# Nine folded spectra groups made by GpSimd, and a 3x3 convolution with its taps in pairs

## The chip, the cores and the metric

The kernel runs on one core of one Trainium2 chip. The metric is the device time of one execution in microseconds (us); lower is better. The engines are TensorE (PE for its matmuls, PEld for its weight loads), VectorE (DVE), ScalarE (ACT), GpSimd (POOL) and SyncE (SP), which issues most of the DMAs.

## The reference

Six blocks run one after the other on an image x of shape (2, 64, 32, 32): neighbourhood attention, a frequency-domain dynamic convolution, gated attention, a spectral filter bank, cosine attention and a recurrent layer. Only the second block changes. Cut to what matters, with `att` the softmaxed gate over 32 kernels:

```python
x = _gn(x)                                                   # group norm, per batch element
att = softmax(sigmoid(x.mean(axis=(2, 3)) @ ksm_w.T), axis=1)          # (2, 32)
agg = einsum('bk,koihwc->boihwc', att, dft_weight)           # (32, 64, 64, 3, 3, 2) summed over k
cw = agg[..., 0] + 1j * agg[..., 1]
kernels = clip(ifft2(cw, axes=(-2, -1), norm='ortho').real, -10.0, 10.0)   # 3x3 taps for each batch element
out = conv_general_dilated(x, kernels, padding=1, feature_group_count=b)   # each image with its own taps
out = (out + bias) * fbm_scale
```

For each pair of channels there are nine complex spectra values, that is 18 real numbers ("groups" below), and only the real part of the inverse transform is kept.

## The kernel before, in words

Tiles have 128 partitions, mostly 2 batch elements x 64 channels, and 1024 columns (the image). Each engine has its own instruction stream, written out by hand; streams wait for each other by counting semaphores, named S("...") in the code. An engine works strictly in the order of its stream, and so does SP with its DMAs.

**The first block** (called l0) ends with the running image `st`, which VectorE completes (lines 1533 to 1535, semaphore st = 1). Its last transposed scores are TensorE's (line 635, semaphore l0_t, two counts for each of 16 groups); after them nothing reads q0 and k0, the tiles of its queries and keys. VectorE's stream in its tail holds reciprocals (L1498), products (L1500) and the residual (L1508).

**The spectra** lie in DRAM as 16 chunks (j) of 576 KB, two of the 32 kernels on the two partition halves, 64 input channels each, and 18 x 64 columns. SP loads them into a ring of four (L511): the first four early in block 1, then the 4.5 MB of `mraw` for a later block (L514, waiting for st = 1), then one chunk for each that TensorE is done with (l1_agg).

**The gate.** VectorE takes group statistics, makes `pooled`, writes the normalized image into the padded `xpad` (L1542, after GpSimd's memset of it, l1_zero), and then the softmax gate with ScalarE (L1546 to L1553) and `attw`, the gate on a diagonal, in three pieces (L1556).

**The aggregation.** For each chunk TensorE runs three f32 matmuls of 384 columns (L718) that sum over the kernels into three PSUM banks, one for each of the three values of the last frequency axis. An f32 matmul is two records in the trace.

**Meanwhile** VectorE, behind `attw` in its stream, works on the later block's weights (L1560 to L1596): gates, `mraw` scaled and summed (L1580, L1582), split into two parts together with ScalarE.

**The transform.** ScalarE copies two of the PSUM banks to SBUF (L1206, L1207); VectorE runs the two three-point transforms (L1603 to L1618) and writes the clipped taps on block diagonals `kd`, one 128x128 matrix for each of nine taps (L1622, semaphore l1_taps).

**The convolution.** TensorE runs for each half of the image nine f32 matmuls of 128x128 on 512 columns (L726), each on `xpad` shifted by one tap. VectorE adds bias, scale and residual for each half (L1626, L1627), and a layer norm follows (L734 onwards).

**GpSimd** in this stretch runs memsets only (L553 to L556, after st = 1).

## Time and profile before

| | |
|---|---|
| median of 3 runs | 711.71 us (711.28 to 711.8) |
| the profiled execution | 713.35 us, of which the span of its instructions is 711.5 us |
| busy, of the span | PE 84%, PEld 56%, DVE 52%, ACT 48%, POOL 5% |
| chain that ended last | PE 68%, DVE 17%, ACT 8%, issue 4%, DMA 2% |
| aggregation, L718 | 96 records, 33.9 us busy |
| convolution, L726 | 36 records, 18.6 us busy |

The chain is found from the last instruction backwards: at each step what released it, or what stood before it on its engine. A stretch of the chain on an engine is time that the end depends on. "Granted clock" is the share of TensorE's full clock (2.4 GHz) that it was given in a stretch; 0.50 is 1.2 GHz.

### The profile page before, as it was taken

Reading aid. Unit: us, or ns where it says so; the run is one execution under the profiler, and the core shown is the slowest. Engines: PE = TensorE matmul, PEld = TensorE weight load, DVE = VectorE, ACT = ScalarE, POOL = GpSimd, SP = SyncE. Lnnn points to the kernel's source line nnn. Section 1 sums busy time; section 2 is a strip of 40 time slices with the busy share of each in tenths; the row PEclk is TensorE's granted clock in tenths of the full one; section 3 lists DMA queues with packets and bytes.
Section 4 is the critical chain, followed back from the end, with each engine's and each line's share of the span. In section 5 each row is a group of like instructions: output and inputs, shape, how many; then the busy total and the mean of one; then the engine's idle time right before and its main releaser. Section 6 shows DMA issues by size and latency. Waiting matters only on the chain.

```text
span 711.5 us, 9335 instructions
## 1 busy us (share of the span) xinstructions
PE 600.9 (84%) x3746; PEld 396.5 (56%) x3746; DVE 368.9 (52%) x674; ACT 341.6 (48%) x512; POOL 34.3 (5%) x38
## 2 busy tenths in 40 slices
PE   2999885795986989998999999999684998994664
PEld 2655443452473444445999999999562433331431
DVE  5556878854237333135633344440447677773526
ACT  4565452210035999962532233330164876773364
POOL 2930001000100000000000000000000000000000
PEclk9999998797958999996899999999878999997667
DMA  8030001880040000000021111210000000000000
GB/s 303 6 134 1 1 2 35 331 283 8 25 150 0 1 0 1 1 1 0 1 60 50 42 59 60 60 30 1 1 1 0 0 1 1 1 1 4 1 0 29
DMA packets 9983, 30.06 MB, mean 42 GB/s; under 512 B 1744, under 2 KB 2512, under 8 KB 9680
## 3 DMA queue, kind: packets, MB, share of 16 engines
q1 hardware_dynamic: 8928, 28.11, 11.6%
q10 hardware_dynamic: 1008, 1.30, 0.6%
q8 instruction: 32, 0.52, 0.3%
q14 instruction: 15, 0.12, 0.1%
HBM read 28.88 MB, written 0.52 MB: 41 GB/s over the span
## 4 chain that ended last, share of the span: by engine, by line
PE 68%; DVE 17%; ACT 8%; issue 4%; DMA 2%; DVEq 0%; ACTq 0%
PE pp L928 9%; PE pp L921 8%; PE pp L989 5%; PE pp L718 4%; PE pp L1016 4%; PE pp L726 3%; PE pp L892 2%; PE pp L893 2%; PE pp L797 2%; DVE q L1810 2%; PE pp L635 2%; PE pp L780 2%; PE pp L614 2%; PE pp L660 2%; PE pp L790 2%
## 5 line engine op out<-in xcount | busy, mean ns | idle before, releaser
L1752 DVE TENSOR_TENSOR wbl<-pp,wbh 128x512 fp32r<-128x512 f32 x64 | 39.8, 683 | 81.5 <-ACT wbh L1299 81.4
L1299 ACT ACTIVATE wbh<-pp 128x512 fp32r<-128x512 f32 x64 | 33.4, 601 | 91.8 <-PE pp L893 91.8
L1342 ACT ACTIVATE p<-pp 128x1024 f32<-128x1024 f32 x64 | 62.1, 1022 | 30.6 <-PE pp L989 30.6
L989 PE MATMUL pp<-q,k 128*128 128x512 f32 x128 | 42.3, 446 | 6.9 <-DVE k L1810 6.7
L570 PE MATMUL pp<-xst,wl 128*128 128x512 f32 x68 | 34.2, 503 | 11.9 <-DVE one L1779 4.3
L989 PEld LDWEIGHTS pp<-q,k 128*128 128x128 f32 x128 | 21.3, 196 | 40.1 <-ACT p L1342 24.7
L928 PE MATMUL pp<-wbh,tzh 128*128 128x256 f32 (+1 forms) x192 | 43.2, 279 | 0.0
L928 PE MATMUL pp<-wbl,tzh 128*128 128x256 f32 (+1 forms) x192 | 43.2, 279 | 0.0
L928 PE MATMUL pp<-wbh,tzl 128*128 128x256 f32 (+1 forms) x192 | 42.4, 275 | 0.0
L1248 ACT ACTIVATE g<-pp 128x1024 f32<-128x1024 f32 (+3 forms) x48 | 36.9, 804 | 7.1 <-PE pp L780 6.8
L1160 ACT ACTIVATE p<-s 128x320 f32<-128x320 f32 (+2 forms) x64 | 24.8, 452 | 32.2 <-DVE s L1492 32.2
L718 PE MATMUL pp<-spec,attw 128*128 128x384 f32 x96 | 33.9, 517 | 4.2 <-DVE attw L1556 3.1
L1823 DVE TENSOR_TENSOR s<-p,p 128x1024 f32<-128x1024 f32 x30 | 35.1, 1220 | 3.1 <-ACT p L1342 2.9
L1479 DVE CUSTOM_DVE_ANT_0 junk<-pp,bias 128x320 f32<-128x320 f32 (+1 forms) x64 | 26.0, 461 | 20.1 <-PE pp L614 20.0
L1712 DVE TENSOR_TENSOR g<-g,cst 128x512 f32<-128x512 f32 x16 | 11.1, 693 | 48.3 <-ACT g L1253 48.3
L892 PE MATMUL pp<-ml,xst 128*128 128x256 f32 x128 | 34.1, 301 | 2.3 <-DVE xst L1457 2.3
L1253 ACT ACTIVATE g<-g 128x2048 f32<-128x2048 f32 (+3 forms) x24 | 35.6, 1485 | 0.8
L1016 PE MATMUL pp<-p,v 128*32 128x512 f32 x256 | 34.1, 604 | 0.0
L893 PE MATMUL pp<-mh,xst 128*128 128x256 f32 x128 | 33.0, 293 | 0.0
L797 PE MATMUL pp<-relp,v2p 128*128 128x512 f32 x64 | 32.5, 610 | 0.0
L1212 ACT ACTIVATE xn<-pp 128x512 f32<-128x512 f32 x8 | 4.8, 597 | 57.0 <-PE pp L734 57.0
L928 PEld LDWEIGHTS pp<-wbh,tzh 128*128 128x128 f32 x192 | 32.0, 190 | 0.0
(332 smaller groups left out, 1308.3 us busy)
## 6 DMA issues: line engine op xcount, KB each, us to landing
spec<-in_spec SPq DMA_DIRECT2D x16, 576.0 KB, 4.7
mraw<-in_mix SPq DMA_DIRECT2D x1, 4480.0 KB, 13.0
tz<-in_phi SPq DMA_DIRECT2D x16, 256.5 KB, 3.7
tz<-in_phi SPq DMA_DIRECT2D x16, 256.0 KB, 3.1
wraw<-in_proj SPq DMA_DIRECT2D x1, 1312.0 KB, 14.4
cst<-in_cst SPq DMA_DIRECT2D x1, 971.5 KB, 11.8
relp<-in_posw SPq DMA_DIRECT2D x1, 960.0 KB, 4.3
mask<-in_mask ACTq DMA_DIRECT2D x1, 736.0 KB, 10.2
```

The lines of the kernel that those rows point to most:

```text
L718: i = mm(fbank[v], attw[:, j, :, :].rearrange("p b c -> p (b c)"), spec[:, j % RING, v * 6 * C:(v + 1) * 6 * C], start=(j == 0), stop=(j = ...
L797: mm(acc2[b][:, a:a + HALF], v2p[:, m * B + b, :, :].rearrange("p h d -> p (h d)"), relp[:, o:o + HALF], start=(m == 0), stop=False, skip_ ...
L892: mm(o, src, ml[:, kc, :, :, :].rearrange("p a k e -> p (a k e)"), start=True, stop=False)
L893: i = mm(o, src, mh[:, kc, :, :, :].rearrange("p a k e -> p (a k e)"), start=False, stop=True)
L921: mm(acc[:, j + d], t[:, 0, d * P:d * P + P], w[:, :, j, :, 0, :], start=(k == 0 and d == 0 and n == 0 and j % 2 == 0), stop=False, skip_g ...
L928: i = mm(acc[:, j + d:z + d, r], t[:, 1, d * P + late:d * P + P + late], w[:, 1 - r, j:z, :, 1, :], start=False, stop=last and n == 2, ski ...
L989: i = mm(ring[p % 2][:, h * HALF:(h + 1) * HALF], k3[:, g, k * P:k * P + P], q3[:, g, a * HALF:(a + 1) * HALF], start=True, stop=True)
L1016: i = mm(pp[2][D3 * h:D3 * h + D3, 0:HALF], v3[:, b, k, D3 * h:D3 * h + D3], p3[(2 * u + h // 2) % P3][:, h % 2 * HALF:h % 2 * HALF + HALF ...
L1248: A_(g2[:, u % 4, :, 0:z - a], pp[1 + u % 2][:, :].rearrange("p (j n) -> p j n", j=2)[:, :, 0:z - a], ACT.Square, scale=float(D2) ** -0.5) ...
L1253: A_(pair2(g2, w), pair2(g2, w), ACT.Silu).then_inc(S("l2_gate"), 1)
L1342: A_(p3[p % P3][:, :], ring[p % 2][:, :], ACT.Exp).then_inc(S("l3_exp"), 1)
L1752: nv.tensor_tensor(wbl[kc % 2][:, n, :, :, :].rearrange("p n a k e -> p (n a k e)"), banks[q % 4], wbh[kc % 2][:, n, :, :, :].bitcast(F32) ...
```

## The change

Two things are rewritten, and the rest follows from them.

**Fold before aggregation.** The real part of the transform needs, of the 18 groups, only nine sums and differences of mirrored frequencies. GpSimd forms them chunk by chunk into `folded` (16 chunks x 9 x 64 columns), two chunks at a time in `fold(n)`: one copy and four tensor_tensor, eight times. `folded` lies at the end of SBUF where q0 and k0 are in the first block, so fold 0 waits for the scores of batch element 0 (l0_t = 16) and fold 4 for those of element 1 (l0_t = 32). SP's ring now follows l1_fold, and the 4.5 MB of `mraw` come behind all 16 chunks. The folds stand ahead of GpSimd's memsets. TensorE then waits for all eight folds and sums the nine groups in two passes, five groups (320 columns) and four (256 columns). ScalarE's two copies go; VectorE's transform is rewritten on the nine groups.

**Taps in pairs.** There are two padded images, one for each batch element: its own 64 partitions hold the image, and the other 64 the same image shifted by one column, which GpSimd copies over (l1_pads). One matmul with 128 rows then applies the taps of columns 0 and 1 of one kernel row (`kw`), and one with 64 rows that of column 2 (`ks`), each with 64 output columns of the array, one batch element on each half. That is 24 matmuls of 512 columns in place of 18. VectorE writes the image in two instructions of 64 partitions.

```diff
         spec = l0("spec", [P, RING, SPEC * C])
         mid = l0.at
-        q0 = l0("q0", [P, B, HEADS // 2, N])
-        k0 = l0("k0", [P, B, HEADS // 2, N])
...
+        end = nc.sbuf_usable_end // 32 * 32
+        top = end - 4 * (KB // 2) * FOLD * C
+        assert l0.at <= top
+        l0 = Map(end - 4 * B * 2 * (HEADS // 2) * N)
+        qk0 = l0("qk0", [P, B, 2, HEADS // 2, N])
+        q0, k0 = qk0[:, :, 0, :, :], qk0[:, :, 1, :, :]
...
-        xpad = l1("xpad", [P, PAD, PAD])
+        xpad = [l1(f"xpad{b}", [P, PAD, PAD]) for b in range(B)]
...
+        l1f = Map(top)
+        assert l1.at <= l1f.at
+        folded = l1f("folded", [P, KB // 2, FOLD, C])
...
                 if j >= RING:
-                    sp.wait_ge(S("l1_agg"), j - RING + 1)
+                    sp.wait_ge(S("l1_fold"), (j - RING) // 2 + 1)
                 sp.dma_start(spec[:, j % RING, :], A["spec"][:, j, :]).then_inc(S(f"ld_spec{j % RING}"), 16)
-                if j == RING - 1:
-                    sp.wait_ge(S("st"), 1)
-                    sp.dma_start(mraw[:, :, :], A["mix"]).then_inc(S("ld_mix"), 16)
+            sp.wait_ge(S("st"), 1)
+            sp.dma_start(mraw[:, :, :], A["mix"]).then_inc(S("ld_mix"), 16)
...
+            def fold(n):
+                if n == 0:
+                    pool.wait_ge(S("l0_t"), 2 * NB)
+                if n == KB // 8:
+                    pool.wait_ge(S("l0_t"), 2 * G0)
+                for j in (2 * n, 2 * n + 1):
+                    pool.wait_ge(S(f"ld_spec{j % RING}"), 16 * (j // RING + 1))
+                x = spec[:, 2 * n % RING:2 * n % RING + 2, :].rearrange("p j (s o) -> p j s o", o=C)
+                y = folded[:, 2 * n:2 * n + 2, :, :]
+                gp = nc.gpsimd
+                gp.tensor_copy(y[:, :, 0, :], x[:, :, 0, :])
+                gp.tensor_tensor(y[:, :, 1:3, :], x[:, :, 1:7:5, :], x[:, :, 2:13:10, :], ALU.add)
+                gp.tensor_tensor(y[:, :, 3:5, :], x[:, :, 7:9, :], x[:, :, 14:12:-1, :], ALU.add)
+                gp.tensor_tensor(y[:, :, 5:7, :], x[:, :, 4:10:5, :], x[:, :, 5:16:10, :], ALU.subtract)
+                gp.tensor_tensor(y[:, :, 7:9, :], x[:, :, 10:12, :], x[:, :, 17:15:-1, :], ALU.subtract).then_inc(S("l1_fold"), 1)
+            for n in range(KB // 4):
+                fold(n)
             pool.wait_ge(S("st"), 1)
-            nc.gpsimd.memset(xpad[:, :, :], 0.0).then_inc(S("l1_zero"), 1)
-            nc.gpsimd.memset(kd[:, :, :], 0.0).then_inc(S("l1_zero"), 1)
+            for b in range(B):
+                nc.gpsimd.memset(xpad[b][:, :, :], 0.0).then_inc(S("l1_zero"), 1)
             nc.gpsimd.memset(arh[:, :, :, :].bitcast(F32), 0.0).then_inc(S("zeros"), 1)
             nc.gpsimd.memset(arl[:, :, :, :].bitcast(F32), 0.0).then_inc(S("zeros"), 1)
+            pool.wait_ge(S("zeros"), 4)
+            pool.wait_ge(S("l1_pad"), B)
+            for b in range(B):
+                r, o = slice(C * b, C * b + C), slice(C - C * b, P - C * b)
+                if b:
+                    pool.wait_ge(S("l1_pads"), b)
+                nc.gpsimd.tensor_copy(xpad[b][o, 1:H + 1, 0:W], xpad[b][r, 1:H + 1, 1:W + 1]).then_inc(S("l1_pads"), 1)
+            pool.wait_ge(S("l1_pads"), B)
...
-            fbank = [pp[0][:, 0:6 * C], pp[0][:, HALF:HALF + 6 * C], pp[1][:, 0:6 * C]]
-            for j in range(KB // 2):
-                for i, (a, _) in enumerate(ATTW):
-                    if j == a:
-                        pe.wait_ge(S("l1_att"), i + 1)
-                pe.wait_ge(S(f"ld_spec{j % RING}"), 16 * (j // RING + 1))
-                for v in range(3):
-                    i = mm(fbank[v], attw[:, j, :, :].rearrange("p b c -> p (b c)"), spec[:, j % RING, v * 6 * C:(v + 1) * 6 * C],
-                           start=(j == 0), stop=(j == KB // 2 - 1))
+            pe.wait_ge(S("l1_fold"), KB // 4)
+            for v, (lo, hi) in enumerate(((0, 5), (5, FOLD))):
+                for j in range(KB // 2):
+                    for i, (a, _) in enumerate(ATTW):
+                        if v == 0 and j == a:
+                            pe.wait_ge(S("l1_att"), i + 1)
+                    i = mm(pp[0][:, v * HALF:v * HALF + (hi - lo) * C], attw[:, j, :, :].rearrange("p b c -> p (b c)"),
+                           folded[:, j, lo:hi, :].rearrange("p s o -> p (s o)"), start=(j == 0), stop=(j == KB // 2 - 1))
                 i.then_inc(S("l1_agg"), 1)
             pe.wait_ge(S("l1_taps"), 1)
-            pe.wait_ge(S("l1_pad"), 1)
+            pe.wait_ge(S("l1_pads"), B)
             for a in range(2):
-                for t in range(TAPS):
-                    dy, dx = divmod(t, 3)
-                    i = mm(pp[2][:, a * HALF:(a + 1) * HALF], kd[:, t, :], xpad[:, a * H // 2 + dy:a * H // 2 + dy + H // 2, dx:dx + W],
-                           start=(t == 0), stop=(t == TAPS - 1))
+                for dy in range(3):
+                    for b in range(B):
+                        mm(pp[2][C * b:C * b + C, a * HALF:(a + 1) * HALF], kw[:, b, dy, :], xpad[b][:, a * H // 2 + dy:a * H // 2 + dy + H // 2, 0:W],
+                           start=(dy == 0), stop=False)
+                for dy in range(3):
+                    for b in range(B):
+                        r = slice(C * b, C * b + C)
+                        i = mm(pp[2][r, a * HALF:(a + 1) * HALF], ks[r, dy, :], xpad[b][r, a * H // 2 + dy:a * H // 2 + dy + H // 2, 2:2 + W],
+                               start=False, stop=(dy == 2))
                 i.then_inc(S("l1_conv"), 1)
...
-            act.wait_ge(S("l1_agg"), KB // 2)
-            A_(f1[:, :], pp[0][:, HALF:HALF + 6 * C], ACT.Copy).then_inc(S("l1_f"), 1)
-            A_(f2[:, :], pp[1][:, 0:6 * C], ACT.Copy).then_inc(S("l1_f"), 1)
...
             dve.wait_ge(S("l1_zero"), 2)
-            nv.tensor_scalar(xpad[:, 1:H + 1, 1:W + 1], st[:, :].rearrange("p (h w) -> p h w", w=W), tiny[:, 8:9], tiny[:, 5:6],
-                             ALU.subtract, ALU.mult).then_inc(S("l1_pad"), 1)
+            for b in range(B):
+                r = slice(C * b, C * b + C)
+                nv.tensor_scalar(xpad[b][r, 1:H + 1, 1:W + 1], st[r, :].rearrange("p (h w) -> p h w", w=W), tiny[r, 8:9], tiny[r, 5:6],
+                                 ALU.subtract, ALU.mult).then_inc(S("l1_pad"), 1)
...
-            v0_ = pp[0][:, 0:6 * C].rearrange("p (c u o) -> p c u o", c=2, u=3)
-            fl = lambda t: t.rearrange("p c u o -> p (c u o)")
-            dve.wait_ge(S("l1_f"), 2)
-            nv.tensor_tensor(fl(fs[:, :, :, :]), f1[:, :], f2[:, :], ALU.add)
-            link(nv.tensor_tensor(fl(fd[:, :, :, :]), f1[:, :], f2[:, :], ALU.subtract))
-            link(nv.tensor_tensor(fe[:, :, :, 0, :], v0_, fs[:, :, :, :], ALU.add))
-            link(nv.scalar_tensor_tensor(out=fs[:, :, :, :], in0=fs[:, :, :, :], scalar=-0.5, in1=v0_, op0=ALU.mult, op1=ALU.add))
-            for y, sg in ((1, 1.0), (2, -1.0)):
-                nv.scalar_tensor_tensor(out=fe[:, 0, :, y, :], in0=fd[:, 1, :, :], scalar=-sg * HS3, in1=fs[:, 0, :, :], op0=ALU.mult, op1=ALU.add)
-                last = nv.scalar_tensor_tensor(out=fe[:, 1, :, y, :], in0=fd[:, 0, :, :], scalar=sg * HS3, in1=fs[:, 1, :, :], op0=ALU.mult, op1=ALU.add)
+            real, imag = pp[0][:, C:5 * C].rearrange("p (s o) -> p s o", o=C), pp[0][:, HALF:HALF + 4 * C].rearrange("p (s o) -> p s o", o=C)
+            def turned(s, da, dy):
+                t = ft[:, s, :, :, :]
+                o = (3 if da < 0 else 0) * C
+                return bass.AP(tensor=t.tensor, offset=t.offset + o, ap=[t.ap[0], [da * C, 3], [dy * C, 3], [1, C]])
+            dve.wait_ge(S("l1_agg"), 1)
+            link(nv.tensor_scalar(fm[:, :, :], real, -0.5, None, ALU.mult))
+            link(nv.tensor_copy(ft[:, :, :, 0, :], bc(real, 2, 2)))
+            dve.wait_ge(S("l1_agg"), 2)
+            for y, sg in ((1, -1.0), (2, 1.0)):
+                for h in range(2):
+                    last = nv.scalar_tensor_tensor(out=ft[:, :, h, y, :], in0=imag, scalar=sg * HS3, in1=fm[:, :, :], op0=ALU.mult, op1=ALU.add)
             link(last)
-            nv.tensor_tensor(fs2[:, :, :], fe[:, 0, 1, :, :], fe[:, 0, 2, :, :], ALU.add)
-            link(nv.tensor_tensor(fd2[:, :, :], fe[:, 1, 1, :, :], fe[:, 1, 2, :, :], ALU.subtract))
-            link(nv.tensor_tensor(fg[:, 0, :, :], fe[:, 0, 0, :, :], fs2[:, :, :], ALU.add))
-            link(nv.scalar_tensor_tensor(out=fs2[:, :, :], in0=fs2[:, :, :], scalar=-0.5, in1=fe[:, 0, 0, :, :], op0=ALU.mult, op1=ALU.add))
-            nv.scalar_tensor_tensor(out=fg[:, 1, :, :], in0=fd2[:, :, :], scalar=-HS3, in1=fs2[:, :, :], op0=ALU.mult, op1=ALU.add)
-            link(nv.scalar_tensor_tensor(out=fg[:, 2, :, :], in0=fd2[:, :, :], scalar=HS3, in1=fs2[:, :, :], op0=ALU.mult, op1=ALU.add))
-            link(nv.tensor_scalar(fg[:, :, :, :], fg[:, :, :, :], 1.0 / 3.0, TAPMAX, ALU.mult, ALU.min))
-            dve.wait_ge(S("l1_zero"), 2)
+            link(nv.tensor_tensor(fu[:, :, :], bc(pp[0][:, 0:C], 1, 3), ft[:, 0, 0, :, :], ALU.add))
+            link(nv.tensor_tensor(fv[:, :, :, :], bc(fu[:, :, :], 2, 3), turned(1, 0, 1), ALU.add))
+            link(nv.tensor_tensor(fg[:, :, :, :], fv[:, :, :, :], turned(2, 1, 1), ALU.add))
+            link(nv.tensor_tensor(fv[:, :, :, :], fg[:, :, :, :], turned(3, -1, 1), ALU.add))
+            link(nv.tensor_scalar(fg[:, :, :, :], fv[:, :, :, :], 1.0 / 3.0, TAPMAX, ALU.mult, ALU.min))
+            nv.tensor_scalar(ks[:, :, :], fg[:, :, 2, :], -TAPMAX, None, ALU.max)
             for b in range(B):
-                r = slice(C * b, C * b + C)
-                last = nv.tensor_scalar(kd[r, :, C * b:C * b + C], fg[r, :, :, :].rearrange("p a y o -> p (a y) o"), -TAPMAX, None, ALU.max)
+                r, o = slice(C * b, C * b + C), slice(C - C * b, P - C * b)
+                nv.tensor_scalar(kw[r, b, :, :], fg[r, :, 0, :], -TAPMAX, None, ALU.max)
+                last = nv.tensor_scalar(kw[o, b, :, :], fg[r, :, 1, :], -TAPMAX, None, ALU.max)
             last.then_inc(S("l1_taps"), 1)
```

## Rows read from the trace of the kernel before

**Rows 1.** The chain that ended last, second block: start us, us, what, record count.
```profile
129.62 12.39 PE pp L718 x30
142.02 6.82 DMA spec<-in_spec
148.89 15.76 PE pp L718 x48
...
173.18 18.57 PE pp L726 x36
```

**Rows 2.** The timeline of VectorE, 125 to 194 us; idle before in brackets.
```profile
125.67 0.81 DVE L1542 TENSOR_SCALAR xpad<-st,tiny 128x1024 f32<-128x1024 f32 x1
...
126.79 0.20 DVE L1546 TENSOR_SCALAR att<-att 128x64 f32<-128x64 f32 x1 [0.31 <-ACT att L1189]
...
154.70 0.62 DVE L1596 TENSOR_TENSOR arl<-mraw,arh 128x192 fp32r<-128x192 f32 x2
...
165.58 0.56 DVE L1603 TENSOR_TENSOR fs<-f,f 128x384 f32<-128x384 f32 x1 [10.26 <-ACT f L1207]
166.05 0.55 DVE L1604 TENSOR_TENSOR fd<-f,f 128x384 f32<-128x384 f32 x1
166.64 0.56 DVE L1605 TENSOR_TENSOR fe<-pp,fs 128x384 f32<-128x384 f32 x1
...
168.10 0.35 DVE L1609 SCALAR_TENSOR_TENSOR fe<-fd,fs 128x192 f32<-128x192 f32 x1
168.36 0.35 DVE L1608 SCALAR_TENSOR_TENSOR fe<-fd,fs 128x192 f32<-128x192 f32 x1
...
171.12 0.46 DVE L1618 TENSOR_SCALAR fg<-fg 128x576 f32<-128x576 f32 x1
171.61 1.51 DVE L1622 TENSOR_SCALAR kd<-fg 64x576 f32<-64x576 f32 x2
...
193.36 0.68 DVE L1634 COPY xc<-pp 128x512 f32<-128x512 f32 x1
```

**Rows 3.** Stretches: from:to, us, busy us (records) by engine, clock, DMA.
```profile
129.60:134.30 4.70, 4.68 (x8) 2.56 (x9) 3.90 (x14) 2.10 (x5) 0.00 (x0) 0.50 0.85 366
134.30:147.80 13.50, 13.50 (x42) 7.71 (x40) 13.01 (x16) 0.00 (x0) 0.00 (x0) 0.99 0.83 257
173.20:178.90 5.70, 5.70 (x7) 2.50 (x8) 0.00 (x0) 0.00 (x0) 0.00 (x0) 0.50 0.00 0
178.90:191.70 12.80, 12.80 (x31) 5.60 (x30) 1.50 (x2) 0.00 (x0) 0.00 (x0) 1.00 0.00 0
325.20:328.80 3.60, 3.60 (x9) 0.83 (x8) 2.19 (x3) 0.69 (x1) 0.00 (x0) 0.50 0.00 0
```

**Rows 4.** Groups by line and shape, TensorE, 32 and 64 output columns: busy us, mean ns.
```profile
L1016 PE MATMUL pp<-p,v 128*32 128x512 f32 x256 | 34.1, 604 | 0.0
...
L872 PE MATMUL pp<-ac,small 128*64 128x512 f32 x8 | 3.7, 1074 | 0.0
```

**Rows 5.** The timeline of GpSimd: start us, us, line, count.
```profile
15.52 17.44 POOL L544 TENSOR_TENSOR bt<-mask,rel 128x224 f32<-128x224 f32 x20 [13.22 <-DVE xst L1457]
...
35.37 5.75 POOL L550 TENSOR_TENSOR wl<-wraw,wh 128x2624 fp32r<-128x2624 f32 x1
121.66 1.06 POOL L553 MEMSET xpad<- 128x1156 f32 x1 [80.54 <-DVE tiny L1535]
```

**Rows 6.** One line's instructions, GpSimd's L544: ns least/median/most, starts, shapes.
```profile
L544 POOL TENSOR_TENSOR bt<-mask,rel x20: 610/857/2062, 15.5 to 32.3; 128x224 f32<-128x224 f32 x8, 128x352 f32<-128x352 f32 x8, 128x320 f32<-128x320 f32 x4
```

**Rows 7.** The timeline: the last scores, and VectorE instructions of two SBUF inputs.
```profile
22.65 1.60 DVE L1468 TENSOR_TENSOR bias<-mask,rel 128x1280 f32<-128x1280 f32 x1
...
109.15 1.03 PE L635 MATMUL pp<-q,k 64*128 64x224 f32 x8
...
112.83 0.42 DVE L1500 TENSOR_TENSOR or<-or,rs 128x256 f32<-128x256 f32 x1
```

**Rows 8.** The loads of the spectra, L511: issue to landing.
```profile
DMA to landing us min/median/max: 3.5/4.7/6.8
```

More of the change, by code:

```diff
@@ L55 @@
 SPEC = 18
+FOLD = 9
 ATTW = ((0, 2), (2, 6), (6, 16))
@@ L254, in build @@
         attp = l1("attp", [P, KB // 2, B])
-        f1 = l1("f1", [P, 3 * C * 2])
-        f2 = l1("f2", [P, 3 * C * 2])
-        fs = l1("fs", [P, 2, 3, C])
-        fd = l1("fd", [P, 2, 3, C])
-        fe = l1("fe", [P, 2, 3, 3, C])
-        fs2 = l1("fs2", [P, 3, C])
-        fd2 = l1("fd2", [P, 3, C])
+        fm = l1("fm", [P, 4, C])
+        ft = l1("ft", [P, 4, 2, 3, C])
+        fu = l1("fu", [P, 3, C])
+        fv = l1("fv", [P, 3, 3, C])
         fg = l1("fg", [P, 3, 3, C])
-        kd = l1("kd", [P, TAPS, P])
+        kw = l1("kw", [P, B, 3, C])
+        ks = l1("ks", [P, 3, C])
         mraw = l1("mraw", [P, FRACS, 2 * KF * C + ARS * C])
+        l1f = Map(top)
+        assert l1.at <= l1f.at
+        folded = l1f("folded", [P, KB // 2, FOLD, C])
         lz = Map(hole)
@@ L322, in build @@
         again5 = l5("again5", [1, 1], I32)
-        assert max(m.at for m in (l0, l1, l2, l2b, l3, l4, l5)) <= nc.sbuf_usable_end
+        assert max(m.at for m in (l0, l1, l1f, l2, l2b, l3, l4, l5)) <= nc.sbuf_usable_end
         block = ctx.enter_context(nc.Block())
```

## The prediction, made before the changed kernel was run

> **What bounds the kernel now.** I read the granted clock and the busy shares first: one core, TensorE busy for 84% of the span, so a change counts where TensorE's work, or a wait for it, ends last. The chain of waits then shows the second block. From 129.62 the chain is TensorE's aggregation to 164.64, with one stretch given to a load of the spectra, and from 173.18 the convolution, 18.57 us [rows 1]. That DMA stretch is no long stall: the records stop for about 1 us, from 147.8 to 148.89 [rows 1, 3]. Between the two stands VectorE's transform, and VectorE's own timeline shows the number that limits the gain: it finishes the later block's weights at 155.32 (154.70 and 0.62) and is idle for 10.26 us until the transform begins at 165.58 [rows 2]. A faster aggregation can win those 10 us and no more; behind them VectorE is late next. The table of stretches gives the clock: aggregation and convolution each begin at 0.50 behind a quiet TensorE, for 4.7 and 5.7 us, and go on at full clock [rows 3].
>
> **The aggregation.** It falls from 18 to 9 groups. At full clock 42 records of 384 columns take 13.5 us, 0.321 us each [rows 3]. The new ones are 32 records of 320 and 32 of 256 columns, half the columns in all: 15.4 us. The first 4.7 us run at half clock and are worth 2.35, so it takes 17.8 us. Begun at 131.7 (below) it ends at 149.5, and VectorE arrives at 157.4. It is hidden by 7.9 us, and so are ScalarE's two copies that go. If VectorE did not cover it, its 17.8 us would count whole.
>
> **GpSimd's folds, and the delay that they bring.** The last four folds need the end of the first block's scores, 110.18 (109.15 and 1.03) [rows 7]. One fold is four additions or subtractions of 256 columns and a copy of 128. The trace has no such fold. Nearest is L544: 20 instructions of the same kind, 224 to 352 columns in short rows, 5888 columns in 17.44 us or 2.96 ns a column, with VectorE at work beside it [rows 5, 6]. So an addition is 0.76 us, and with 0.25 for the copy (between the rates of a memset and of L544) a fold is 3.3 us. The lower end is L550's 2.19 ns a column [rows 5], 2.5 us a fold; the upper end is the longest L544, 2.06 us each [rows 6], 8.5 us a fold. I take 3.3, as those rows are the nearest in size and are measured under load.
>
> The ring holds two pairs of chunks. Folds 4 and 5 find theirs loaded long before; the pair for fold 6 is asked for when fold 4 ends, that for fold 7 when fold 5 ends. A load lands after 4.7 us (3.5 to 6.8) [rows 8]; with the issue of the second I take 5.0 for a pair. Fold 7 then ends at 110.2 + 3 x 3.3 + 5.0 = 125.1 (1.2 less or 2.1 more at the ends of the load's range). Behind it stand the memsets of the two padded images, which before ran at 121.66; at 1.06 each [rows 5] they end at 127.2. VectorE's image writes wait for them. There are two now, each of 1024 columns on half the partitions, so I charge 0.81 and the 0.03 to the next instruction twice, as for the one at 125.67 [rows 2]: 128.9. Queued behind this wait on VectorE are the whole gate chain, which before began at 126.79 [rows 2], `attw` for which TensorE waits, and the weights of the later block. All of these move by 2.1 us. If GpSimd is in time, the second write alone moves them by 0.6.
>
> Folds 0 to 3 lie beside the whole second half of the first block and are charged nothing; without that cover their 4 x 3.3 = 13 us would come on top. The `mraw` load keeps its start, as all chunks are asked for before st = 1. GpSimd's shift copies (l1_pads) have from about 129 to the convolution, 30 us; nothing waits for them earlier. `folded` takes no place that anything else then needs.
>
> **The transform.** It starts at 155.35 + 2.1 = 157.45 in place of 165.58: 8.1 us earlier. Its price: unlinked instructions of 384 columns step by 0.47 us, of 192 by 0.26, a dependent one costs 0.12 more (0.59 at 384) [rows 2]; so about 0.05 us + 1.09 ns a column. New: a multiply of 256 read from PSUM, 0.45; a copy of 512 from PSUM, 0.71 (0.68 and the step); four of 256, 3 x 0.33 + 0.45; one dependent of 192, 0.38; three of 576, 2.40; the scale and clip of 576, 0.49; five tap writes of 192, 1.40. Sum 7.3, against 7.54 before (165.58 to 173.12): 0.3 less. An error of 20% either way is 1.5.
>
> **The convolution.** 24 matmuls with 64 output columns take the place of 18 with 128. If the two halves of the array work beside each other, these are 12 steps. L1016, with 32 output columns, has 256 records in 34.1 us; at 0.43 us each in sequence they would be 110. L872, with 64 as here, has 8 in 3.7 us at clock 0.50, where one alone takes 5.7/7 = 0.81 [rows 3, 4]. So both rows say that the parts run together. Before, 5.7 us at half clock (worth 2.85) and 12.8 at full make 36 records, 0.43 each [rows 3]. New: 24 steps of 0.43 = 10.4; 5.7 us at half clock do 2.85 of it, the other 7.5 at full: 13.3 us, 5.3 less than 18.57. Bounds: in sequence 48 x 0.43 + 2.85 = 23.5 (5 more than before); at full clock from the start 10.4.
>
> **Sum.** 8.1 + 0.3 + 5.3 = 13.7 us. The profiled execution, 713.35 with its span of 711.5, would become 699.7; it lies 1.64 above the median of the runs shown. From that median, 711.71, the forecast is 698.0, its own range 696 to 700.5.
>
> **Rivals.** *GpSimd in time.* The folds run at L550's rate with loads of 3.5, done at 110.2 + 7.5 + 3.8 = 121.5, and the delay is 0.6: 1.5 more gained, and 0.5 if the clock rises after 4.7 us also in the convolution: 696.0. For it: no other load runs then. Against it: VectorE's work beside it.
>
> *VectorE and GpSimd hold each other up.* While L1468, VectorE's addition of two SBUF tiles, ran for 1.60 us amid the L544s, one L544 took 2.06 us, the median being 0.86 [rows 6, 7]: GpSimd lost, and VectorE, at 0.05 + 1.09 x 1.28 = 1.45 by the price above, little. Turned round, VectorE's critical chain pays: three L1500 [rows 7] between 110 and 121 wait for one addition each, 2.3 us; an image write waits for a memset, 0.7; the gate chain waits for the two shift copies, 1 us each at a memset's rate. That is 5.0 more: 703.0. The Trainium skill, SBUF — State Buffer, "Who interferes with whom", speaks for this rival: a VectorE instruction with two SBUF inputs and a GpSimd instruction that reads SBUF exclude each other, and the one that issues first keeps the other out until it is done. The trace agrees for the case in which GpSimd is the loser; the other order no row here shows.
>
> *The pairs don't run as pairs.* Then the change does not do what it says: 23.5 us of convolution, 10.2 more than forecast, 708.2; at half clock throughout 20.6, 705.3. [Rows 4] speak against the first; for the second speaks that half of the steps use only 64 rows of the array.
>
> *Folds too slow.* If each addition takes what the longest L544 took, a fold is 8.5 us, longer than its load: 110.2 + 34.0 = 144.2, and with memsets and image writes the gate chain starts at 148.0, 21.2 late. That eats the 15.8 that the change wins without any delay, and 5.4 more: 717.1, slower. It decides from 7.1 us a fold, 1.7 an addition. Against it: only one of the twenty is known to be that long, and few instructions with two SBUF inputs stand in VectorE's tail.
>
> **Chances.** Forecast 0.58, GpSimd in time 0.11, mutual hold 0.17, no pairs 0.07, folds too slow 0.07. The range 694.5 to 705 takes in the first three with 1.5 us for the transform, and leaves out most of the last two. Beyond 0.2%, 1.4 us, a change can be told from none: faster 0.92, within 0.01, slower 0.07.
>
> **What would show it.** Right: the transform starts directly behind VectorE's last weight instruction at about 157.5, TensorE having finished the aggregation about 8 us before; the convolution takes 13.3 us, its records in twos; eight folds of about 3.3 us, the last near 125; memsets end near 127 and the gate chain starts near 128.9. Wrong: VectorE still idle ahead of the transform (aggregation or loads bound it); the gate chain late by more than 4 us; convolution steps of 0.43 for one record instead of two; or the first block longer than before, which would be the mutual hold.

## The result, and the profile after

The changed kernel takes 704.88 us (median of four executions, 703.39 to 705.62), the kernel before 711.5 us (four, 710.81 to 711.8): a ratio of 0.9906 [0.9885 to 0.9926]. The gain is 6.6 us, half of the 13.7 forecast. The two profiled executions are 9.2 us apart (713.35 and 704.17; spans 711.5 and 702.3). One later trace of the changed kernel fell in a slower state of the chip (714.33 us at a clock of 0.875) and is left out below.

First the chain of waits of the changed kernel in the second block: start us, us, what, count. It answers to [rows 1].

```profile
127.01 2.67 DVE pooled L1575
129.68 0.53 DVE xpad L1579
130.24 0.82 DVE xpad L1579
131.09 0.21 DVE att L1583
...
159.57 0.54 DVE arl L1633 x2
160.11 0.35 DVE fm L1645
...
167.66 5.39 PE pp L759 x12
```

TensorE's aggregation has left the chain, as forecast: from the gate to the transform it is VectorE's work, with short steps of ScalarE's. But the chain opens with `pooled` for 2.67 us, an instruction of 128 columns. The timeline of the engines says why (start us, us, engine, line, tile, count; idle before in brackets; L1535 is the old L1500, L1579 the old L1542, L1583 the old L1546).

```profile
112.85 0.78 DVE L1535 TENSOR_TENSOR or<-or,rs 128x256 f32<-128x256 f32 x1
115.34 0.83 DVE L1535 TENSOR_TENSOR or<-or,rs 128x256 f32<-128x256 f32 x1
115.84 0.91 POOL L574 TENSOR_TENSOR folded<-spec 128x256 f32<-128x256 f32 x1
...
119.19 0.91 DVE L1535 TENSOR_TENSOR or<-or,rs 128x256 f32<-128x256 f32 x1
...
123.22 0.29 POOL L570 COPY folded<-spec 128x128 f32<-128x128 f32 x1 [1.16 <-DMA spec<-in_spec]
...
125.51 0.73 POOL L574 TENSOR_TENSOR folded<-spec 128x256 f32<-128x256 f32 x1
...
126.17 2.06 POOL L580 MEMSET xpad<- 128x1156 f32 x2
127.01 2.67 DVE L1575 TENSOR_SCALAR pooled<-cst,tiny 128x128 f32<-128x128 f32 x1
128.17 0.74 POOL L581 MEMSET arh<- 128x768 f32 x1
128.27 2.79 DVE L1579 TENSOR_SCALAR xpad<-st,tiny 64x1024 f32<-64x1024 f32 x2
128.85 0.74 POOL L582 MEMSET arl<- 128x768 f32 x1
131.09 0.20 DVE L1583 TENSOR_SCALAR att<-att 128x64 f32<-128x64 f32 x1
131.19 2.14 POOL L589 COPY xpad<-xpad 64x1024 f32<-64x1024 f32 x2 [1.59 <-DVE xpad L1579]
132.65 1.24 DVE L1590 TENSOR_SCALAR attp<-att,tiny 64x16 f32<-64x16 f32 x4
134.49 17.94 PE L751 MATMUL pp<-folded,attw 128*128 128x320 f32 x64 [4.08 <-DVE attw L1593]
159.49 0.62 DVE L1633 TENSOR_TENSOR arl<-mraw,arh 128x192 fp32r<-128x192 f32 x2
160.03 0.42 DVE L1645 TENSOR_SCALAR fm<-pp 128x256 f32<-128x256 f32 x1
```

GpSimd's four memsets run without a gap from 126.17 to 129.59. `pooled` is issued 0.84 us into them and ends at 129.68, 0.09 behind the last. Elsewhere it takes 0.29. The three last products (L1535) took 0.42 or 0.43 each before ([rows 7] has the first); beside folds they take 0.78, 0.83 and 0.91, which is 1.26 us more, and the first block ends at 122.7 in place of 121.5. The fold's addition at 115.84, 0.91 in place of 0.73, shows GpSimd waiting in its turn: here VectorE did get in between two instructions of GpSimd's, which it did not in the run of memsets. An instruction of one column ahead of `pooled` (L1450, at 125.67) takes 0.58 beside the last fold, and took 0.22 before. `attp` (L1590) takes 1.24 beside the shift copies (L589).

Stretches of the changed kernel (from:to, us, busy us with records of PE, PEld, DVE, ACT, POOL; clock, DMA share, GB/s): the convolution, beside [rows 3].

```profile
167.60:173.00 5.40, 5.34 (x14) 1.26 (x14) 0.01 (x1) 0.00 (x0) 0.00 (x0) 0.50 0.00 0
173.00:181.20 8.20, 8.20 (x39) 2.27 (x37) 1.50 (x2) 0.00 (x0) 0.00 (x0) 1.00 0.00 0
```

It takes 13.6 us, at half clock for the first 5.4 (before: 5.7). At full clock 39 records fit in 8.2 us; before it was 31 in 12.8. So the pairs do run as pairs.

### The profile page after: what moved, and what is told of

Same layout as the page of the kernel before. It is cut to its first block, busy times and chain, and to the rows that moved or that the text cites. A ratio compares the mean times of both kernels' runs of the same rounds, so it can differ in the third digit from the quotient of the medians.

```text
span 702.3 us, 9343 instructions
## 1 busy us (share of the span) xinstructions
PE 582.4 (83%) x3726; PEld 388.3 (55%) x3726; DVE 375.1 (53%) x674; ACT 341.2 (49%) x510; POOL 61.6 (9%) x80
## 4 chain that ended last, share of the span: by engine, by line
PE 64%; DVE 22%; ACT 7%; issue 5%; DMA 1%; DVEq 0%; ACTq 0%
PE pp L966 9%; PE pp L959 8%; PE pp L1027 5%; PE pp L1054 4%; PE pp L930 2%; PE pp L835 2%; PE pp L931 2%; DVE q L1849 2%; PE pp L818 2%; PE pp L669 2%; PE pp L828 2%; PE pp L694 2%; PE pp L1039 2%; PE pp L648 2%; PE pp L604 2%
## 5 line engine op out<-in xcount | busy, mean ns | idle before, releaser
L818 PE MATMUL pp<-q,k 128*128 128x512 f32 (+3 forms) x96 | 26.6, 392 | 6.4 <-DVE k L1702 5.2
L966 PEld LDWEIGHTS pp<-wbl,tzh 128*128 128x128 f32 x192 | 31.9, 189 | 0.0
```

The source lines that it names most:

```text
L818: i = mm(pp[1 + u % 2][:, HALF * j:HALF * j + z - a], k2[:, b, 2 * hp + j, lo:lo + P], q2[:, b, hp, a:z], start=True, stop=True)
L966: i = mm(acc[:, j + d:z + d, r], t[:, 1, d * P + late:d * P + P + late], w[:, 1 - r, j:z, :, 1, :], start=False, stop=last and n == 2, ski ...
```

## The experiments

**The theories.** H: VectorE and GpSimd hold each other up, so the late gate chain comes from single instructions made long by a neighbour's. Its rival L: the gate chain is late only since GpSimd's folds and memsets end late, and what stands in VectorE's queue waits for them by semaphore; a long `pooled` is then no cause. B: the gain is made in the second block but given back behind it. X: one profiled execution is no fair base for the sum.

All kernels were read at the same places: the end of the first block (st = 1), the start of the gate chain, the last bias instruction of the convolution, and the last instruction of the residual at the end. All are us from the span's start, from each trace's timeline; "block 2" and "behind" are differences. Each row is one execution, except the first two.

| kernel | block 1 ends | gate chain | convolution ends | block 2 | its convolution (mean clock) | behind |
|---|---|---|---|---|---|---|
| before, three traces | 121.5, 122.9, 121.4 | 126.8, 128.2, 126.7 | 191.8, 191.5, 189.3 | 70.2, 68.6, 67.9 | 18.6 (.85), 17.3 (.91), 17.6 (.90) | 515.2, 514.1, 514.2 |
| after, two traces | 122.7, 124.3 | 131.1, 133.1 | 181.3, 183.0 | 58.6, 58.7 | 13.6 (.80), 13.3 (.83) | 516.5, 516.5 |
| fold_only | 124.9 | 133.1 | 187.3 | 62.4 | 18.3 (.86) | 518.4 |
| pairs_only | 121.8 | 127.6 | 186.4 | 64.6 | 12.8 (.86) | 515.5 |
| stt | 124.3 | 133.1 | 182.6 | 58.4 | 12.9 (.85) | 516.2 |
| gap | 122.4 | 128.3 | 179.5 | 57.1 | 12.5 (.88) | 515.2 |
| act_mid | 124.6 | 130.4 | 180.0 | 55.4 | 13.5 (.81) | 516.9 |
| act_mid_fill | 124.7 | 130.5 | 179.3 | 54.7 | 12.7 (.87) | 516.4 |
| mid_psum | 121.9 | 127.7 | 176.1 | 54.2 | 12.3 (.89) | 515.2 |
| mid_psum_fill | 123.3 | 129.6 | 177.1 | 53.8 | 11.0 (1.00) | 516.4 |

**The two kernels again, unchanged**, for a second trace of each.

> The kernel before, unchanged, for a second trace. Theory of the clock (what was gained at the end of the convolution is partly lost or won later, because the stretches at 1.2 GHz fall otherwise in each execution): the second block's stretches come out within 0.5 us of the first trace, the span differs from 711.5 by up to 2 us, and the whole difference lies in stretches whose granted clock differs. Rival (a fixed cost of the changed kernel behind the second block): this trace equals the first everywhere, 711.5.

> The changed kernel, unchanged, for a second trace. Theory of the clock: the convolution ends again near 181.3, but the rest, 521.0 us in the first trace, comes out 1 to 2 us longer or shorter with another granted clock. Rival (fixed cost): the rest is 521.0 again within 0.3.

The kernel before took 711.48 us, ratio to itself 0.9989 [0.9964 to 1.0013]; the changed one 705.64, 0.9908 [0.9873 to 0.9942]. The gain stands. The table shows X at work: the convolution of the kernel before took 17.3 us in this trace, 18.6 in the one that the forecast was made from; the expectation had put the second block within 0.5 us. For B speaks the changed kernel: behind its convolution it took as long as in its first trace, where the theory of the clock, which is X here, expected 1 to 2 us more or less. "What stays open" below looks into that.

**stt: `pooled` in another form.** It is written as an instruction with two SBUF inputs, the constant ones and again the ones; the constant factor goes into the one-column instruction ahead of it (not shown), and nothing moves.

```diff
-nv.tensor_scalar(pooled[:, :], K("ones128"), tiny[:, 9:10], float(P), ALU.mult, ALU.mult)
+nv.scalar_tensor_tensor(out=pooled[:, :], in0=K("ones128"), scalar=tiny[:, 9:10], in1=K("ones128"), op0=ALU.mult, op1=ALU.mult)
```

> One instruction changed in its form: pooled is made by scalar_tensor_tensor with two SBUF inputs in place of tensor_scalar. Theory of the hold (GpSimd's memsets keep VectorE's tensor_scalar waiting): pooled takes 0.3 us in place of 2.67, yet the gate chain still starts near 131.1, since the image writes are tensor_scalar too and wait for the memsets as before; time within 1 us of the changed kernel. Rival (the wait is one of semaphores or of the record): pooled stays near 2.7 us, or the gate chain comes 2.4 us earlier.

It took 708.59 us, 0.9949 [0.993 to 0.9968]. Timeline of this kernel, VectorE and GpSimd:

```profile
129.07 0.35 DVE L1575 SCALAR_TENSOR_TENSOR pooled<-cst,tiny 128x128 f32<-128x128 f32 x1
...
130.33 2.72 DVE L1579 TENSOR_SCALAR xpad<-st,tiny 64x1024 f32<-64x1024 f32 x2 [0.91 <-POOL xpad L580]
130.92 0.73 POOL L582 MEMSET arl<- 128x768 f32 x1
...
133.08 0.20 DVE L1583 TENSOR_SCALAR att<-att 128x64 f32<-128x64 f32 x1
```

Amid the same memsets the new form takes 0.35 us: the hold belongs to the form of instruction. But the chain gains nothing, as the image writes then stand against the two last memsets, 2.72 in place of 1.65, and end after them. Here L is right in part: the image writes wait for the `xpad` memsets by semaphore (the 0.91 in brackets), and that alone makes the gate late; the hold adds 1.07 to it. The trace's second block, 58.4, is that of the changed kernel, and its execution took 705.17 us at a mean clock of 0.898; the other three took 708.14 to 710.89 at 0.886 or 0.887, and the median is theirs. So it lies 2.95 above the changed kernel beside it (705.64), where at most 1 us was expected; why the clock was lower in three of four, the runs don't show.

**gap: the image writes moved out of the way**, behind `mix_pq` (VectorE's last weights before it waits 2.6 us for ScalarE), on top of stt.

```diff
-            dve.wait_ge(S("l1_zero"), 2)
-            for b in range(B): ... nv.tensor_scalar(xpad[b][r, 1:H + 1, 1:W + 1], ...)   # ahead of the gate chain
+            dve.wait_ge(S("l1_zero"), 2)
+            for b in range(B): ... nv.tensor_scalar(xpad[b][r, 1:H + 1, 1:W + 1], ...)   # behind mix_pq
```

> The same change of pooled, and VectorE's two image writes moved from ahead of the gate chain to its idle gap of 2.57 us behind the weights (while ScalarE makes the high parts). Theory of the hold: gate chain at 128.4 in place of 131.1, the first aggregation record near 131.3 in place of 134.5, the transform near 156.9 in place of 160.0, 3 us less in all, about 701.5. Rival (the gate chain is late for another reason, such as the end of the folds alone): less than 1 us gained.

It took 702.64 us, 0.9861 [0.9844 to 0.9877], 3.0 us less than the changed kernel beside it (705.64); about 701.5 was expected. Its timeline, VectorE and GpSimd:

```profile
128.27 1.93 DVE L1578 TENSOR_SCALAR att<-att 128x64 f32<-128x64 f32 x1 [1.03 <-ACT att L1227]
...
129.41 0.74 POOL L582 MEMSET arl<- 128x768 f32 x1
...
154.78 3.02 POOL L589 COPY xpad<-xpad 64x1024 f32<-64x1024 f32 x2 [24.63 <-DVE xpad L1626]
155.65 3.22 DVE L1630 TENSOR_TENSOR ml<-mraw,mh 128x1024 fp32r<-128x1024 f32 x2 [1.00 <-ACT arh L1241]
```

The gate chain is ready at 128.3 instead of 131.1, with no wait by semaphore left for GpSimd. Yet its first instruction, 0.20 us elsewhere, is held for 1.93, until the memsets end at 130.15. L has no explanation for that; H has. The moved shift copies then meet the later block's weights: `ml` 3.22 in place of 2.36, the copies 3.02 in place of 2.14. Both pay.

**Each half by itself.** fold_only keeps the folds and the new aggregation and transform, with the old image, `kd` and the 18 matmuls; pairs_only keeps the two images, `kw` and `ks`, with the old 18 groups.

```diff
 fold_only, the convolution
-                        mm(pp[2][C * b:C * b + C, a * HALF:(a + 1) * HALF], kw[:, b, dy, :], xpad[b][...], ...)
+                    i = mm(pp[2][:, a * HALF:(a + 1) * HALF], kd[:, t, :], xpad[:, ...], start=(t == 0), stop=(t == TAPS - 1))
 pairs_only, the aggregation
-                    i = mm(pp[0][...], attw[:, j, :, :]..., folded[:, j, lo:hi, :]..., ...)
+                    i = mm(fbank[v], attw[:, j, :, :]..., spec[:, j % RING, v * 6 * C:(v + 1) * 6 * C], ...)
```

> One half of the change alone: folds on GpSimd, aggregation and transform on nine groups, but the convolution of before (18 matmuls of 128x128, one padded image, taps on block diagonals). If the two halves add and the hold is part of the fold: gate chain near 130.5 to 131 after an end of block 1 near 122.7, transform near 159.5, convolution 18.6 us, its end near 186.5, 5 us earlier than before; time 4 to 6 us below before. Rival (the fold's gain is eaten by the hold whole): end near 191 and time within 1.5 us of before.

> The other half alone: the aggregation and transform of before, with two padded images, shift copies on GpSimd and taps in pairs. If the halves add: no folds beside the first block, so its end is as before near 121.5 to 122.9; one image write more (0.6) and the copies beside the gate chain (up to 0.5); convolution 13.6 us in place of 18.6; the block ends 4 us earlier than before and the time is 3.5 to 5 us lower. Rival (the pairs need the other half, or the clock takes their gain back): less than 2 us.

fold_only took 709.41 us and pairs_only 709.78, both 0.9962 ([0.9939 to 0.9986] and [0.9934 to 0.999]). Against the mean second block of the kernel before, 68.9, they win 6.5 and 4.3, together 10.8; the whole change wins 10.3. In the second block the halves add up. In time each gives less than expected: 2.1 and 1.7 us by the medians (the kernel before took 711.52 beside them), 2.7 each by the ratio, where 4 to 6 and 3.5 to 5 stood. For pairs_only the rival's "less than 2 us" is not excluded, and fold_only's trace, its slowest execution of ten, has the longest stretch behind the convolution, 518.4.

The timeline of fold_only's VectorE has the hold:

```profile
129.36 2.66 DVE L1561 TENSOR_SCALAR pooled<-cst,tiny 128x128 f32<-128x128 f32 x1
```

That of pairs_only, without folds and with its memsets over by 125.37, has not; but it has the one beside the shift copies:

```profile
124.63 0.74 POOL L557 MEMSET arl<- 128x768 f32 x1
...
125.75 0.29 DVE L1554 TENSOR_SCALAR pooled<-cst,tiny 128x128 f32<-128x128 f32 x1
125.95 1.65 DVE L1558 TENSOR_SCALAR xpad<-st,tiny 64x1024 f32<-64x1024 f32 x2
...
127.75 2.15 POOL L564 COPY xpad<-xpad 64x1024 f32<-64x1024 f32 x2 [2.38 <-DVE xpad L1558]
...
129.20 1.25 DVE L1569 TENSOR_SCALAR attp<-att,tiny 64x16 f32<-64x16 f32 x4
```

So the folds' part in the delay is that they push the memsets from in front of the gate into it.

**act_mid: no work of GpSimd's beside the gate.** On top of stt, ScalarE writes both images and both shifted ones, and GpSimd's memsets wait for VectorE's first scaling of `mraw`.

```diff
-            pool.wait_ge(S("st"), 1)
+            pool.wait_ge(S("mix_s0"), 1)
...
-                nc.gpsimd.tensor_copy(xpad[b][o, 1:H + 1, 0:W], xpad[b][r, 1:H + 1, 1:W + 1]).then_inc(S("l1_pads"), 1)
...
+                A_(xpad[b][r, 1:H + 1, 1:W + 1], x, ACT.Identity, bias=tiny[r, 11:12], scale=tiny[r, 5:6])
+                A_(xpad[b][o, 1:H + 1, 0:W], x, ACT.Identity, bias=tiny[r, 11:12], scale=tiny[r, 5:6]).then_inc(S("l1_pads"), 1)
```

> The changed kernel with everything taken away that could be held behind the end of block 1: pooled by scalar_tensor_tensor; the image and its shifted copy written by ScalarE, which is idle then, in place of VectorE's two writes and GpSimd's two copies; GpSimd's four memsets moved behind the first scaling of mraw, beside VectorE instructions that are not tensor_scalar. Theory of the hold: gate chain starts 1.9 us behind the same point as before, no record of it is longer than before, transform about 35.1 us behind the end of block 1 as 33.8 + a wait (before: 33.8 to its last weight instruction), that is near 157, convolution end near 178; time 12.5 to 14 us below before, near the 698 forecast. Rival (the hold accounts for the gate chain only, and something else took the rest): time no lower than with the image writes in the gap, 702.6.

It took 702.48 us, 0.9878 [0.9839 to 0.9916]. Its timeline, VectorE and GpSimd:

```profile
117.19 0.84 DVE L1534 TENSOR_TENSOR or<-or,rs 128x256 f32<-128x256 f32 x1
121.06 0.95 DVE L1534 TENSOR_TENSOR or<-or,rs 128x256 f32<-128x256 f32 x1
...
130.40 0.20 DVE L1578 TENSOR_SCALAR att<-att 128x64 f32<-128x64 f32 x1 [0.97 <-ACT att L1219]
...
140.95 7.73 DVE L1615 SCALAR_TENSOR_TENSOR mraw<-mraw,gate 128x2240 f32<-128x2240 f32 x3
140.98 2.06 POOL L580 MEMSET xpad<- 128x1156 f32 x2 [12.74 <-DVE mraw L1612]
```

No gate instruction is held, and the second block is 55.4 us: 3.2 less than in the changed kernel, and less than the 56.5 that the forecast amounts to (70.2 less 13.7). The three scalings of two SBUF inputs run beside all four memsets in 7.73 us; in fold_only, with the memsets over, the same three take 7.72. What folds still hold are the products of the first block and a one-column instruction ahead of `pooled` (0.65 us at 127.61).

In time nothing of the shorter block arrives. 12.5 to 14 us below the kernel before were expected and 9.0 were found (711.52 beside it), and 702.48 is no lower than gap's 702.64, the sign of the rival. In the traces act_mid takes 1.7 us less than gap in the second block, and 1.7 more behind it (516.9 and 515.2).

**mid_psum: those products read from PSUM**, on top of act_mid. The two last of them take their first operand from PSUM rather than from ScalarE's copy of it.

```diff
-nv.tensor_tensor(or0[:, e % 2, r], or0[:, e % 2, r], rs0[:, e % 2, r], ALU.mult)
+nv.tensor_tensor(or0[:, e % 2, r], pp[3][:, r] if e == LAST0 else or0[:, e % 2, r], rs0[:, e % 2, r], ALU.mult)
```

> Built on act_mid: the last two products of block 1's tail (or0 times rs0) read or0's source in PSUM instead of SBUF, so that they have one SBUF input. Theory of the hold (a VectorE instruction with two SBUF inputs waits for GpSimd's folds): these two take 0.42 us as before the change, in place of 0.84 and 0.95, and the end of block 1 comes 0.9 us earlier against the last scores than in act_mid; the third, at the first place, stays at 0.78. Rival (they are long because the folds slow every VectorE instruction): still above 0.7.

Its VectorE timeline; the first of the three still has two SBUF inputs:

```profile
112.95 0.79 DVE L1534 TENSOR_TENSOR or<-or,rs 128x256 f32<-128x256 f32 x1
115.44 0.43 DVE L1534 TENSOR_TENSOR or<-pp,rs 128x256 f32<-128x256 f32 x1
118.89 0.42 DVE L1534 TENSOR_TENSOR or<-pp,rs 128x256 f32<-128x256 f32 x1
```

With one SBUF input they take 0.43 and 0.42, beside the same folds, and the first block ends 11.55 us behind the start of fold 4 (121.93 less 110.38), where act_mid took 12.47. H holds in the first block too. The time, 701.86 and 0.9875 [0.9853 to 0.9897], can't be told from act_mid's; 0.95 us is too little for that.

**Fillers: TensorE kept busy up to the convolution.** act_mid_fill and mid_psum_fill add 16 and 18 matmuls behind the aggregation, into a PSUM bank that nobody reads.

```diff
+            for _ in range(18):
+                mm(pp[1][:, 0:HALF], attw[:, 0, :, :]..., folded[:, 0, 0:8, :]..., start=True, stop=True)
```

> The same with 16 matmuls of 512 columns into an unused bank of PSUM behind the aggregation, whose result nobody reads; they only keep TensorE at work until the taps are ready. Theory of the clock: the convolution runs at full clock from its first record, 10.6 us in place of 13.6, and the layer norm behind it too, 3 us or more less in all. Rival (the first part of the convolution is slow for a reason other than the clock, such as its 128x64 weights): still 13.6 us.

> The same with 18 filler matmuls ahead of the convolution, so that TensorE stands idle for less than 1 us before it (2.2 us with 16, and the clock was at 0.68 over the first 5.4 us of the convolution). Theory of the clock: granted clock 1.0 in all of the convolution, which takes 10.6 us. Rival: the clock falls all the same, above 12 us.

The 16 fell short: 701.96 us is only 0.5 below act_mid, where 3 were expected. The timeline of act_mid_fill and its stretch show a pause of 2.22 us ahead of the convolution, and a clock of 0.68 over the next 5.4.

```profile
166.60 4.49 PE L753 MATMUL pp<-xpad,kw 128*64 128x512 f32 x12 [2.22 <-DVE kw L1659]
...
166.60:172.00 5.40, 5.39 (x18) 1.50 (x20) 0.00 (x0) 0.00 (x0) 0.00 (x0) 0.68 0.00 0
```

The 18 of mid_psum_fill reach up to it:

```profile
150.54 15.61 PE L747 MATMUL pp<-folded,attw 128*128 128x512 f32 x36
166.09 2.80 PE L753 MATMUL pp<-xpad,kw 128*64 128x512 f32 x12
...
166.10:177.10 11.00, 11.00 (x50) 3.14 (x50) 1.50 (x2) 0.00 (x0) 0.00 (x0) 1.00 0.00 0
```

The convolution takes 11.0 us, all at full clock. The eleven traces without fillers in the table have mean clocks of 0.80 to 0.91 there, so act_mid_fill's 0.87 shows nothing, and 1.00 does. act_mid_fill's ratio is 0.9849 [0.9817 to 0.988]; mid_psum_fill took **698.97 us (697.08 to 699.84), 0.9825 [0.9804 to 0.9846]**, 12.6 us below the kernel before (711.57 beside it), 2.9 below mid_psum, and better than both kernels. How the 2.9 divide isn't shown: the two traces differ by only 0.4 in the second block, and they are mid_psum's fastest execution and mid_psum_fill's slowest.

**The two kernels a third time**, beside the last pair.

> The kernel before, a third trace. Open: behind the second block the changed kernels' traces are 0.5 to 3.7 us longer than the two of before (514.1 and 515.2 us from the end of the convolution to the last sum; eight others 515.2 to 518.4). Theory of the clock: this is where the stretches at 1.2 GHz fall in the later blocks, and it differs from execution to execution of one kernel: this trace can lie anywhere from 514 to 517, with the layer norm ahead of the mixing and the last block as the places that differ. Rival (a fixed cost of the change): 514.1 to 515.2 again.

> The changed kernel, a third trace, for the same. Theory of the clock: from the end of the convolution to the last sum 514 to 518, the difference in the same places. Rival (a fixed cost): 516.4 or 516.5 again.

713.63 us, 1.0024 [1.0005 to 1.0044], and 705.35, 0.9918 [0.9889 to 0.9947]. The first of these intervals is that of a kernel against itself and leaves out 1, so 0.2% between two kernels tells nothing. The third trace of before, 514.2 behind the convolution, fits both expectations.

## Why the prediction was half right

**What held.** The aggregation took 17.94 us (forecast 17.8) and ended 7.6 us ahead of the transform (7.9): it is hidden, and the transform starts directly behind VectorE's last weights, 159.49 and then 160.03. A fold took 3.0 to 3.4 us (3.3); fold 5 ended at 116.75 (116.8 by the sum's terms). The pairs run two at a time. The rivals *no pairs* and *folds too slow* are out. So is *GpSimd in time*.

**Where 13.7 became 6.6.** In the two profiled executions the convolution ends 10.5 us earlier (191.8 and 181.3), not 13.7:

- *The load of the last pair of chunks*, charged 5.0 us, took 6.5: fold 5 ended at 116.75, fold 7 began at 123.22. The fold itself was 0.3 shorter (3.02). So fold 7 ended at 126.24 where the forecast has 125.1: 1.1. Why is not tested; the pair ahead of it took 5.5 (113.36 to 118.84), and the two overlap. The load lies within the bounds given for that term, but the value taken was too low.
- *The image writes beside memsets*, charged at 0.81 each and not held: 1.1. By the timeline they could begin at 128.27 and, at pairs_only's 1.65, be over at 129.9; the gate chain started at 131.09. stt shows the same 1.07 with `pooled` out of the way. With the load this is the step that failed: the gate chain 2.1 us late in the sum, 4.3 in the trace.
- *`attp` beside the shift copies*: 1.24 in place of 0.76, 0.5, not charged.
- *Transform and convolution*: 7.6 in place of 7.3, and 13.6 in place of 13.3: 0.6, small misses of size.

That is 3.3 for the 3.2 that are missing. Behind the convolution, where the sum charged nothing, the changed kernel is 1.3 slower (515.2 and 516.5): 9.2 are left, which is what the two profiled executions differ by. The last 2.6 of the 7.1 missing is theory X: the execution behind the forecast was 1.85 above the median of its kernel, that of after 0.7 below its own. The forecast corrected the level for this, but not the terms: 1.1 us of the convolution's gain belonged to that one execution (18.6 against 17.3 and 17.6 in the two others).

**The rival that came true** is *VectorE and GpSimd hold each other up*, given 0.17. Two of the signs of being wrong appeared: the gate chain more than 4 us late, and a longer first block, which the prediction names as this rival's. Of its prices the three products cost 1.26 (2.3 priced), the image writes 1.1 (0.7), the shift copies 0.5 (2). The products' part should be hidden in the changed kernel, since `pooled` there ends with the memsets whenever it is issued; it can count once these are moved, and no run's time shows it. So it is luck that the rival's 703.0 lies near 704.88: of its 5.0 us 2.9 appeared, 1.3 of them in products that should be hidden, and the rest of the distance has the other causes above. The rival had the engines but not the main place: it named no `pooled`, and priced one memset where a run of four kept VectorE out. The forecast read the contention as a matter of two SBUF inputs, as its example had [rows 6, 7]. The Trainium skill, SBUF — State Buffer, "Who interferes with whom", has both kinds of case: an instruction of two SBUF inputs contends with GpSimd's reads and not with its writes, and a `tensor_scalar` can enter a mode that takes both ports and so contends with GpSimd altogether. The traces agree with each: 0.35 us for two inputs amid memsets, 2.67 for a `tensor_scalar`, 0.43 beside folds once an operand is in PSUM. Only the second half of that rule bore on the gate chain.

**What stays open.** Behind the convolution the ten traces of changed kernels take 515.2 to 518.4 us, on average 516.3, and the three of before 514.1 to 515.2. Most of the difference lies in layer norms with part of their time at half clock. Between the two profiled executions it is the one ahead of the spectral filter bank, in the kernel before

```profile
329.80:338.40 8.60, 5.57 (x37) 4.25 (x36) 5.52 (x13) 4.01 (x8) 0.00 (x0) 0.86 0.00 0
```

and in the changed kernel:

```profile
318.80:329.30 10.50, 7.86 (x38) 5.99 (x36) 5.46 (x12) 4.36 (x9) 0.00 (x0) 0.66 0.00 0
```

It takes 1.9 us longer, with 2.3 more of TensorE's time at the lower clock. In the changed kernel's second trace it takes 8.6 us again, at 0.89; there it is the layer norm ahead of the last block that takes 11.3 us at 0.65, in place of 9.7 at 0.85 in the first. So the two 516.5 agree in their sum alone, and are no proof of a fixed cost. The first layer norm, directly behind the convolution, is no proof either: up to the third block's projections it takes 10.3 us at 0.76 in the changed kernel, and 10.6 at 0.70, 9.5 at 0.83 and 9.5 at 0.84 in the three traces of before. Whether the change shifts the half-clock stretches for good (theory B), or each execution falls as it falls, these runs don't settle; it is 1 to 2 us of the 7 that are missing.

## What to carry to other kernels

Work moved to an idle GpSimd is not free for VectorE: look in VectorE's timeline for what will run beside it, and ask of each instruction whether it is a `tensor_scalar` or has two SBUF inputs, and of GpSimd's whether they read or only write. For a `tensor_scalar` a run of memsets without gaps is priced at all that is left of it, and a memset that has slack belongs where VectorE does long two-input work. A sum made from one profiled execution carries that execution's clock in its terms, so a gain of one or two per cent wants a second trace before it is split into parts.

## What the runs showed of the hardware

- A `tensor_scalar` of VectorE's did not get in between two of GpSimd's memsets: `pooled` waited for the rest of the run (2.67 us, ending 0.09 behind the last), and so did the gate's first instruction in gap (1.93). Beside folds a product of two SBUF inputs waited for one instruction only (0.83 for 0.42), and the next addition of the fold waited for it (0.91 for 0.73).
- Both engines pay when they meet: `ml` 3.22 for 2.36, the copies beside it 3.02 for 2.14.
- The time of one and the same kernel goes with the clock that its execution was granted: that of before took 709.73 us at a mean clock of 0.911 and 714.72 at 0.899. A difference of 3 us between two single executions says little.
- After a pause of TensorE of 2.22 us the next 5.4 us had a mean clock of 0.68, between its two levels of 1.2 and 2.4 GHz; behind matmuls up to 166.15 the convolution had 2.4 GHz throughout, 11.0 us against the 12.3 (mean clock 0.89) of the same kernel without them.
